# Finishing the last pair tile by tile, with x added in SBUF for the last two pairs

## The edit

In the last step, x for the last two pairs (C21's first and second) is loaded into the x ring ahead of time, at slot 6. C21's first pair gets x by a GpSimd tensor add in SBUF in place of the accumulating transfer. C21's second pair leaves the pair functions: sum, sigmoid, product, magnitude and threshold run on each of its two tiles, x is added to the first tile by GpSimd and to the second by VectorE, and each tile has a store of its own. The diff, without the new semaphores:

```diff
--- before.py
+++ after.py
...
@@ -343,9 +351,17 @@
             step, r = divmod(slot, SLOTS)
             if r == 0:
                 step, r = step - 1, SLOTS
-            if step < 1 or step >= steps or r not in POST_SLOT:
+            if step < 1 or step >= steps or r not in POST_SLOT or (step, POST_SLOT[r]) == LAST_PAIR:
                 return None
             return step, POST_SLOT[r]
+
+
+        LAST = steps - 1
+        LAST_PAIR = (LAST, C21 + 1)
+        last_ring = (POSTS * steps - 1) % GATED_RING
+
+        def last_x(pair):
+            return (8 * steps + pair) % X_RING
 
         def norms_of(slot):
 
@@ -445,10 +461,28 @@
                              src[blk + c, chunk:chunk + 2].rearrange("a p n -> p a n"))\
                     .then_inc(x_loaded[xp % X_RING], 16)
 
+            def load_last_x(pair):
+                xp = 8 * steps + pair
+                before, k = divmod(xp - X_RING, 8)
+                wait_normed(sp, before, *pair_order(before)[k])
+                src, blk = x_of(LAST)
+                chunk, c = post_chunk(C21 + pair)
+                sp.dma_start(xs[:, last_x(pair), :, :], src[blk + c, chunk:chunk + 2].rearrange("a p n -> p a n"))\
+                    .then_inc(x_loaded[last_x(pair)], 16)
+
+            def store_last_tile(i):
+                sp.wait_ge(last_tiles[i], 1)
+                _, blk = x_of(LAST)
+                chunk, c = post_chunk(C21 + 1)
+                sp.dma_start(out_dram[blk + c, chunk + i], gated[:, last_ring, i, :]).then_inc(stored[last_ring], 16)
+
             def store_sum(step, post):
                 n = nth(step, post)
                 r = n % GATED_RING
-                sp.wait_ge(summed[r], 16 * (n // GATED_RING + 1))
+                if (step, post) == (LAST, C21):
+                    sp.wait_ge(last_added, 1)
+                else:
+                    sp.wait_ge(summed[r], 16 * (n // GATED_RING + 1))
                 _, blk = x_of(step)
                 chunk, c = post_chunk(post)
                 sp.dma_start(out_dram[blk + c, chunk:chunk + 2].rearrange("a p n -> p a n"), gated[:, r, :, :])\
@@ -503,6 +537,9 @@
                 post = post_of(slot - 3)
                 if post:
                     store_sum(*post)
+                if slot == SLOTS * LAST + 6:
+                    load_last_x(0)
+                    load_last_x(1)
                 for prep in preps_of(slot, "store"):
                     store_split(*prep)
                 for layer, e, _ in preps_of(slot, "load"):
@@ -511,8 +548,10 @@
                     done, first = divmod(slot - at, SLOTS)
                     if first == 0 and 0 <= done < steps - 1 and done % layer_steps == layer_steps - 1:
                         reload(done, phase)
+            store_last_tile(0)
+            store_last_tile(1)
             for r in range(GATED_RING):
-                sp.wait_ge(stored[r], 16 * len(range(r, POSTS * steps, GATED_RING)))
+                sp.wait_ge(stored[r], 16 * (len(range(r, POSTS * steps, GATED_RING)) + (1 if r == last_ring else 0)))
 
         @block.tensor
         def _(pe):
@@ -643,6 +682,17 @@
                 act.wait_ge(gated_ready, n + 1)
                 nc.scalar.activation(z_of(step, post), gated[:, n % GATED_RING, :, :], ACT.Abs).then_inc(magnitudes, 1)
 
+            def last_gate(i):
+                act.wait_ge(last_products_added, i + 1)
+                z, e = z_of(*LAST_PAIR)[:, i, :], 2 + i
+                nc.scalar.activation(z, z, ACT.Sigmoid, bias=bias[:, LAYERS - 1, QUARTER + e:QUARTER + e + 1],
+                                     scale=z_scale[:, LAYERS - 1, e:e + 1]).then_inc(last_gates, 1)
+
+            def last_magnitude(i):
+                act.wait_ge(last_gated, i + 1)
+                nc.scalar.activation(z_of(*LAST_PAIR)[:, i, :], gated[:, last_ring, i, :], ACT.Abs)\
+                    .then_inc(last_magnitudes, 1)
+
             def normalise(step, j, c):
                 quarter, pair = pair_order(step)[j]
                 xp, b = 8 * step + j, BATCHES * step + j // 2
@@ -773,6 +823,10 @@
                     sum_piece(*prep)
                 for prep in preps_of(slot, "high"):
                     high_weights(*prep)
+            for i in range(2):
+                last_gate(i)
+            for i in range(2):
+                last_magnitude(i)
 
         @block.vector
         def _(dve):
@@ -810,6 +864,26 @@
             def sum_c21(step, a):
                 dve.wait_ge(u3_ready, twice(step, a))
                 add_saved(step, A22_T4, a, u_sum, None, c21_ready)
+
+            def last_sum(i):
+                dve.wait_ge(products, products_of(LAST, A22_T4, 2 + i))
+                dve.wait_ge(u3_ready, twice(LAST, 1))
+                z = z_of(*LAST_PAIR)[:, i, :]
+                nc.vector.tensor_tensor(z, u_sum[:, 2 + i, :], z, ALU.add).then_inc(last_products_added, 1)
+
+            def last_gating(i):
+                dve.wait_ge(last_gates, i + 1)
+                dve.wait_ge(stored[last_ring], 16 * (POSTS * steps // GATED_RING - 1))
+                nc.vector.scalar_tensor_tensor(
+                    out=gated[:, last_ring, i, :], in0=z_of(*LAST_PAIR)[:, i, :], scalar=1.0 / X_SCALE,
+                    in1=normed(B21, LAST, 1)[:, i, :], op0=ALU.mult, op1=ALU.mult).then_inc(last_gated, 1)
+
+            def last_keep(i):
+                dve.wait_ge(last_magnitudes, i + 1)
+                nc.vector.scalar_tensor_tensor(
+                    out=gated[:, last_ring, i, :], in0=z_of(*LAST_PAIR)[:, i, :],
+                    scalar=threshold[:, LAYERS - 1:LAYERS], in1=gated[:, last_ring, i, :],
+                    op0=ALU.is_ge, op1=ALU.mult).then_inc(last_kept, 1)
 
             def gating(step, post):
                 n, a = nth(step, post), post_pair(post)
@@ -974,8 +1048,10 @@
                         sum_c12(step, r - 11)
                     if r == 13:
                         sum_c21(step, 0)
-                if r == 0 and step > 1:
+                if r == 0 and 1 < step < steps:
                     sum_c21(step - 1, 1)
+                if slot == SLOTS * steps:
+                    last_sum(0)
                 done = post_of(slot - 1)
                 if done:
                     keep(*done)
@@ -999,6 +1075,16 @@
                     low_weights(*prep)
                 if post:
                     gating(*post)
+            last_sum(1)
+            for i in range(2):
+                last_gating(i)
+            for i in range(2):
+                last_keep(i)
+
+            dve.wait_ge(last_kept, 2)
+            dve.wait_ge(x_loaded[last_x(1)], 16 * ((8 * steps + 1) // X_RING + 1))
+            nc.vector.tensor_tensor(gated[:, last_ring, 1, :], gated[:, last_ring, 1, :], xs[:, last_x(1), 1, :],
+                                    ALU.add).then_inc(last_tiles[1], 1)
 
         @block.gpsimd
         def _(pool):
@@ -1024,6 +1110,11 @@
                 src, blk = x_of(step)
                 chunk, c = post_chunk(post)
                 pool.wait_ge(kept, n + 1)
+                if (step, post) == (LAST, C21):
+                    pool.wait_ge(x_loaded[last_x(0)], 16 * (8 * steps // X_RING + 1))
+                    nc.gpsimd.tensor_tensor(gated[:, r, :, :], gated[:, r, :, :], xs[:, last_x(0), :, :], ALU.add)\
+                        .then_inc(last_added, 1)
+                    return
                 nc.gpsimd.dma_start(gated[:, r, :, :], src[blk + c, chunk:chunk + 2].rearrange("a p n -> p a n"),
                                     accum_op=ALU.add).then_inc(summed[r], 16)
 
@@ -1133,6 +1224,10 @@
                     combine(0, *sums)
                 for prep in preps_of(slot, "combine"):
                     combine(*prep)
+            pool.wait_ge(last_kept, 1)
+            pool.wait_ge(x_loaded[last_x(1)], 16 * ((8 * steps + 1) // X_RING + 1))
+            nc.gpsimd.tensor_tensor(gated[:, last_ring, 0, :], gated[:, last_ring, 0, :], xs[:, last_x(1), 0, :],
+                                    ALU.add).then_inc(last_tiles[0], 1)
 
 
 def kernel(**inputs):
```

More of the change, by code:

```diff
@@ L180, in build @@
         summed = [sem(f"summed{r}") for r in range(GATED_RING)]
+        last_added = sem("last_added")
+        last_products_added = sem("last_products_added")
+        last_gates = sem("last_gates")
+        last_gated = sem("last_gated")
+        last_magnitudes = sem("last_magnitudes")
+        last_kept = sem("last_kept")
+        last_tiles = [sem(f"last_tile{i}") for i in range(2)]
         stats_ready = sem("stats_ready")
```

## The program it belongs to

```
def conv_ref(coeffs, W, b, threshold):
    gate = sigmoid(einsum('bcnd,ed->bcne', coeffs, W) + b)
    gated = coeffs * gate
    return where(abs(gated) < threshold, 0.0, gated)

x = x + conv_ref(_gn(x), L0_conv_W, L0_conv_b, L0_conv_threshold)   # _gn: group norm, 32 groups
...
x = x + conv_ref(_gn(x), L3_conv_W, L3_conv_b, L3_conv_threshold)
```

## Baseline

| | us |
|---|---|
| median of 3 runs | 2423.44 (2423.09 to 2425.31) |
| the profiled execution's own time | 2419.88 |
| its span | 2418.3 |
| TensorE matmul busy | 2347.5 (97% of the span) |
| VectorE busy | 2030.6 (84%) |
| ScalarE busy | 1975.6 (82%) |
| GpSimd busy | 1855.6 (77%) |

### Profiler output for the unedited kernel

How to read it: one execution, slowest core, us unless ns; L and a number is a source line. 1 busy time by engine, 2 the same in 40 slices (tenths; PEclk the granted TensorE clock), 3 DMA queues, 4 the chain that set the end, 5 groups by cost and what they waited for, 6 DMA issues and landing times. The chain is left out here.

```text
span 2418.3 us, 32812 instructions
## 1 busy us (share of the span) xinstructions
PE 2347.5 (97%) x10864; PEld 1065.9 (44%) x10864; DVE 2030.6 (84%) x2681; ACT 1975.6 (82%) x3422; POOL 1855.6 (77%) x1401
## 2 busy tenths in 40 slices
PE   6899999999999999999999999999999999999997
PEld 3344444444444444444444444444444444444443
DVE  8798998989889898898988989899897787877764
ACT  6879788788797889888788887988878977877963
POOL 3778778787787877788778787877878777778763
PEclk9999999999999999999999999999999999999998
DMA  5668686678976778766997767878688767667755
GB/s 209 161 168 203 169 213 168 188 205 216 288 192 176 190 192 210 198 179 163 259 270 197 203 157 207 205 178 210 172 246 234 201 157 183 157 153 196 183 113 131
DMA packets 244203, 465.66 MB, mean 193 GB/s; under 512 B 16448, under 2 KB 37952, under 8 KB 244032
## 3 DMA queue, kind: packets, MB, share of 16 engines
q1 hardware_dynamic: 174400, 329.32, 38.6%
q0 software_dynamic: 69632, 134.23, 34.0%
HBM read 307.25 MB, written 156.24 MB: 192 GB/s over the span
## 5 line engine op out<-in xcount | busy, mean ns | idle before, releaser
L531 PE MATMUL banks<-n_hi,w_hi 128*128 128x512 f16 x3472 | 1316.0, 379 | 22.1 <-POOL n_lo L1033 22.1
L531 PE MATMUL banks<-n_lo,w_hi 128*128 128x512 f16 x3472 | 1315.9, 379 | 0.0
L531 PE MATMUL banks<-n_hi,w_lo 128*128 128x512 f16 x3472 | 1315.9, 379 | 0.0
L654 ACT ACTIVATE n<-xs,coef 128x128 f32<-128x128 f32 x2016 | 837.9, 499 | 65.0 <-DVE coef L856 65.0
L636 ACT ACTIVATE banks<-banks,bias,z_scale 128x512 f32<-128x512 f32 x512 | 361.1, 741 | 262.5 <-DVE banks L784 251.6
L531 PEld LDWEIGHTS banks<-n_hi,w_hi 128*128 128x128 f16 x3472 | 339.7, 98 | 435.3 <-POOL n_lo L1033 28.5
L531 PEld LDWEIGHTS banks<-n_hi,w_lo 128*128 128x128 f16 x3472 | 339.7, 98 | 409.7
L531 PEld LDWEIGHTS banks<-n_lo,w_hi 128*128 128x128 f16 x3472 | 339.7, 98 | 407.0
L826 DVE SCALAR_TENSOR_TENSOR gated<-banks,threshold,gated 128x1024 f32<-128x1024 f32 x256 | 328.4, 1283 | 123.1 <-ACT banks L644 120.4
L1027 POOL DMA_DIRECT2D gated<-out_t x192 | 235.7, 1227 | 205.8 <-DVE gated L826 201.8
L837 DVE BATCH_NORM_STATS2 stats<-xs 128x6 f32<-128x256 f32 x1024 | 353.7, 413 | 11.2 <-DMA xs<-x_t 5.9
(11 more groups left out here) (96 smaller groups left out, 2108.8 us busy)
## 6 DMA issues: line engine op xcount, KB each, us to landing
out_t<-gated SPq DMA_DIRECT2D x256, 512.0 KB, 6.1
xs<-out_t SPq DMA_DIRECT2D x192, 512.0 KB, 6.1
gated<-out_t POOLq DMA_DIRECT2D x192, 512.0 KB, 7.1
xs<-x_t SPq DMA_DIRECT2D x64, 512.0 KB, 6.0
gated<-x_t POOLq DMA_DIRECT2D x64, 512.0 KB, 7.4
landed<-w_t SPq DMA_DIRECT2D x24, 512.0 KB, 4.6
w_split<-split_hi SPq DMA_DIRECT2D x84, 128.0 KB, 4.8
w_split<-split_lo SPq DMA_DIRECT2D x84, 128.0 KB, 2.1
```

What stands on the lines that cost most here:

```text
L531: last = nc.tensor.matmul(banks[:, bank(step, phase, e // 2).start + e % 2, :], w[:, phase, e, k * P:(k + 1) * P], n[:, quarter, k, :], st ...
L654: last = nc.scalar.activation(of_sample(to, s), of_sample(src, s), ACT.Identity, scale=coef[:, b % 2, 0, col:col + 1], bias=coef[:, b % 2, ...
```

## Forecast, written ahead of the run

TensorE was taken to bound almost all of the run, unchanged; the tail would end near 2411.4 rather than 2418.3, 6.9 us earlier, with early loads free. Forecast 2416.6 us, range 2414.4 to 2419.0.

## Measured

The edit hardly moved the run time (-0.33%).

The changed kernel takes 2415.3 us (median, 2412.91 to 2419.74) against 2423.27 us for the kernel before in the same comparison: 8.0 us less, a ratio of 0.9967 with a 95% interval of 0.9956 to 0.9978 (5.3 to 10.7 us less). The profiled execution took 2416.53 us, with a span of 2414.8 us.

What follows compares the result with a forecast made beforehand.

Steps and rivals of the forecast that it cites:

- TensorE would be left alone: Almost all of the run: bound by TensorE, and the change leaves that part as it was.
- The chain on the last pair: Tail: sum, gate, product, magnitude and keep, overlapped by tiles, would end near 2405.9 rather than 2407.83.
- The second add: Tail, last pair's second tile: the add of x would end near 2406.6, after the keep near 2405.9.
- GpSimd would add x to C21's first pair: Tail, older pair of the last two: the add in SBUF would run from about 2402.7 to 2405.1.
- C12's second pair: Store queue: this pair keeps its accumulating transfer, its store stands ahead of the last three, so it sets the end.
- The landing: Accumulating transfer of C12's second pair: issued at 2399.05, it would land about 7 us later, near 2406.0.
- From there to the end: Last stores: 1.5 MB at 384 GB/s takes 4.1 us; with start and finish the end comes near 2411.4.
- The two loads of x moved ahead: Early loads of x for the last two pairs: they should cost nothing.
- The way in which it could have been slower: Last step: added loads delay stores freeing the gated ring, gating holds TensorE, about 2428.5 us; slower had chance 0.03.

## Looking back

### Why the prediction was right on the time, and which terms missed

The kernel was forecast at 2416.6 us and measured at 2415.3. The main cause is that the accumulating transfers of the last two pairs, and the stores that waited on them in the one store queue, left the end. Before, the last transfer was issued at 2408.33 and took 6.6 us to land, and its store ended the program 16.9 us after the end of the last product; after, that tail is 9.3 us. With x added in SBUF and the last pair still finished whole, the tail was 12.4 us. With the tiles alone, transfers kept, it was 16.1 us and the time no better. So taking the two transfers away is worth 4.5 us by itself, and the tiles 0.8 us by themselves but 3.1 us more (12.4 to 9.3) once the transfers are gone. Of these 3.1 us, 1.6 are the chain, whose last threshold ends 4.8 us after the last product in place of 6.4, and 1.2 the last add, 1.10 us on one tile in place of 2.34 on the pair.

Both pairs are needed. With the transfer kept on the first of the two pairs only, the tail was 13.0 us: stores go out in order, and the finished tiles waited 2.9 us behind that pair's store (2409.6 to 2412.5).

Step by step:

- TensorE would be left alone: nothing speaks against it. The last product came 4.1 us later in the profile after, but that shift was there in full 200 us ahead of the end.
- The chain on the last pair would shrink: the last threshold ends 4.8 us after the last product, forecast 4.5; before it was 6.4. The last add ended 5.9 us after it, forecast 5.2. The second add, VectorE's, had been taken as 0.7 us and took 1.10.
- GpSimd would add x to C21's first pair from 1.3 to 3.7 us after the last product: measured 1.3 to 3.7.
- C12's second pair, which keeps its transfer and stands ahead of the last stores in the queue, was named as what then sets the end. The runs bear this out, but narrowly. With the last two adds left out, so that the last tile was ready 1.1 us sooner, the tail did not fall (9.5 us), and the end came 6.0 us after the store of C12's second pair, as in the changed kernel. With that pair's transfer left out the tail fell, but only to 8.7 us: there the end waits for the adds on the last tiles. With both left out it was 8.4. So a second limit, which the prediction did not weigh, stands 0.6 us behind the first.
- Two terms of that step missed. The landing was taken as about 7 us and took 5.6; the same transfer had taken 6.0 in the kernel before, so the longer figure could have been avoided. The store went out 3.3 us after the last product, not 4.6. From there to the end the forecast had 5.4 us, of which 4.1 for the 1.5 MB of three pairs (1.57 million bytes) at 384 GB/s; it took 6.0. The rate was nearly right, 371 GB/s over the 5.0 us up to 2413.8, but the engines moved 1.87 million bytes in that time, since the store of C12's first pair was still under way. The misses go opposite ways, 1.3 us early and 0.6 us late, so the tail came out at 9.3 us against the forecast 10.0, and that it came so near is in part luck.
- The two loads of x moved ahead would cost nothing: they were issued at 2362.9 and 2363.4, took 7.4 and 8.2 us to land, and were first needed at 2406.9; the trace after shows no engine waiting for them. The Trainium skill, page "DMA: Bandwidth & Descriptors", section "Rules for kernel authors", advises to issue a DMA early and wait on its semaphore late, so that its fixed cost is hidden; this trace agrees, with those 7.4 and 8.2 us hidden.
- The way in which it could have been slower, loads that hold up the gated ring and so TensorE, did not occur: the last product ends 201.9 us after the start of one and the same earlier sum in both profiles. Its price, some 5 us, was not worked out from rows.

Halving a transfer gave nothing. With the tiles alone, the two transfers of 256 KB took 6.9 and 7.6 us, where the one of 512 KB in the kernel before took 6.6 us. The Trainium skill, page "DMA: Bandwidth & Descriptors", section "Anatomy of one DMA — SWDGE (gpsimd) path", puts a transfer issued by GpSimd at a fixed part of about 2.0 us and a part for the bytes. By its fit, an estimate, 512 KB would take 3.2 us and 256 KB 2.6. The trace differs, in the size and in that the halves were no shorter. These transfers accumulate, and another was still under way beside the two halves; which of the two made them longer was not tried apart.

One thing stays open. In the timed runs, which were another comparison than that of the changed kernel, the kernels with the tiles alone and with the first pair's transfer kept stood at +1.8 and -1.8 us against before, 2 us or more above what their tails say (-0.8 and -3.9). The time at which the last product comes differs by up to 7 us among the eight profiled executions (2401.4 to 2408.5), so part of this can be spread, but its cause was not found.

### What to carry to other kernels

When an output waits for a transfer at the very end, load its last operand early and add it on an engine: 6.6 us of landing became an add of 1.1 to 2.3 us. Stores go out in order, so do it for the outputs just ahead in the store queue too: a transfer kept on the pair before gave back 3.7 us of the 7.6, while the one kept on the pair before that costs some 0.6 us. Splitting the last work into tiles gained 3.1 us of tail once no transfer followed it; in front of the transfer it gained 0.8 us in the tail and nothing in the time.

### What was not expected of the hardware

- A store took longer to issue where it came right behind others. The two tile stores took 344 and 345 ns to issue where the queue had gaps ahead of them (the transfer of C12's second pair left out), 345 and 447 ns in the changed kernel, and 882 and 1200 ns where they came right behind the store of the pair before (the last adds left out). Whether the longer issue cost anything at the end was not tried apart.
- A 256 KB store landed in 2.0 to 2.2 us behind a queue with gaps, in 2.7 to 2.8 us in the changed kernel and in 3.6 to 3.9 us behind a full queue.
- VectorE's add of x on a 128x512 tile in SBUF took 1.10 us, the first half of it while GpSimd was still adding to the other tile, where its sum of a tile in PSUM, of the same size, took 0.69 us; what of this is the company and what the operands was not tried apart.
